# A two-layer graph network on one core: coefficients behind the first group's edge steps, targets' rows normalized by VectorE in a new order, and x1's rows in x's buffers

**Profiler page.** One profiled execution on the slowest core, in us unless ns is written; L12 is line 12 of the kernel. 1 busy time (PEld: TensorE's weight loads), 2 busy tenths in 40 slices (PEclk: granted clock), 3 DMA queues, 4 the chain that ended last, 5 costly groups with the idle time before them and its releaser, 6 DMA issues.

```text
span 1550.6 us, 25824 instructions
## 1 busy us (share of the span) xinstructions
PE 1207.5 (78%) x5882; PEld 846.9 (55%) x5882; DVE 1197.1 (77%) x3160; ACT 948.6 (61%) x3701; POOL 946.9 (61%) x713
## 2 busy tenths in 40 slices
PE   2778878776777777776774899999996778887875
PEld 2667767665666566655663466666664334443332
DVE  4887887778777877778774799999996667867764
ACT  2766666688888888888884467667764112222211
POOL 6878778777766655544412644444531788888883
PEclk9876676788887888788887899999998889988987
DMA  5565554355555555555546588788887577767762
GB/s 122 104 98 101 96 101 95 82 149 140 146 142 149 142 143 148 140 144 137 149 115 197 172 275 274 263 264 272 277 269 239 158 230 269 218 215 230 237 228 54
DMA packets 198418, 270.73 MB, mean 175 GB/s; under 512 B 54003, under 2 KB 159467, under 8 KB 191965
## 3 DMA queue, kind: packets, MB, share of 16 engines
q1 hardware_dynamic: 130844, 110.68, 28.0%
q10 hardware_dynamic: 21120, 127.25, 23.5%
q0 software_dynamic: 46400, 32.22, 10.0%
HBM read 191.99 MB, written 77.97 MB: 174 GB/s over the span
## 4 chain that ended last, share of the span: by engine, by line
PE 30%; ACT 21%; issue 13%; POOL 12%; DVE 12%; DMA 9%; SPq 2%; ACTq 1%; DVEq 0%; POOLq 0%
PE bank L1008 9%; PE bank L880 8%; ACT sq_d L676 8%; POOL out L630 6%; POOL gat L639 5%; PE bank L864 5%; PE bank L869 5%; DMA xin<-in_x 4%; ACT ne L685 3%; PE bank L874 2%; DVE zd L1134 2%; ACT sq_e L676 2%; ACT mv_d L669 2%; ACT nd L685 2%; ACT fd L697 2%
## 5 line engine op out<-in xcount | busy, mean ns | idle before, releaser
L1008 PE MATMUL bank<-scaled,wt 128*128 128x500 f32 x800 | 388.8, 606 | 13.5 <-DVE scaled L1332 13.5
L552 POOL DMA_INDIRECT gat<-in_x,gidx x200 | 250.6, 1253 | 188.3 <-DVE x1e L1291 119.2
L864 PE MATMUL bank<-ident,nd 125*128 125x125 f32 x1200 | 223.8, 317 | 142.8 <-DVE nd L1129 123.6
L676 ACT ACTIVATE sq_d<-bank 125x128 bf16<-125x128 f32 x800 | 209.3, 276 | 148.2 <-PE bank L880 137.1
L552 POOL DMA_INDIRECT gat<-tab,sidx x100 | 158.3, 1583 | 205.8 <-PE bank L864 129.0
L1332 DVE TENSOR_TENSOR scaled<-fe,coefb 128x1000 f32<-128x1000 f32 x200 | 237.5, 1195 | 40.2 <-PE bank L1008 22.1
L864 PEld LDWEIGHTS bank<-ident,nd 125*128 125x128 f32 x1200 | 155.3, 161 | 206.7 <-DVE nd L1129 109.7
L676 ACT ACTIVATE sq_e<-bank 125x128 bf16<-125x128 f32 x300 | 77.5, 268 | 233.6 <-PE bank L869 231.3
L1008 PEld LDWEIGHTS bank<-scaled,wt 128*128 128x128 f32 x800 | 142.5, 198 | 122.9 <-issue 87.7
L639 POOL DMA_INDIRECT gat<-tab,sidx x100 | 133.4, 1334 | 77.4 <-DMA tab<-ye 47.2
L697 ACT ACTIVATE fd<-bank,ln 128x500 f32<-128x500 f32 x200 | 151.9, 760 | 35.5 <-PE bank L864 35.0
(11 more groups left out here) (137 smaller groups left out, 2128.8 us busy)
## 6 DMA issues: line engine op xcount, KB each, us to landing
coefb<-coef_dram ACTq DMA_DIRECT2D x50, 2000.0 KB
xin<-in_x ACTq DMA_DIRECT2D x96, 250.0 KB
out<-outr SPq DMA_DIRECT2D x100, 224.0 KB
own_dram<-fo SPq DMA_DIRECT2D x50, 250.0 KB, 2.1
own<-own_dram SPq DMA_DIRECT2D x50, 250.0 KB
tab<-ne SPq DMA_DIRECT2D x50, 224.0 KB
tab<-ye SPq DMA_DIRECT2D x50, 224.0 KB
x_dram<-x1e SPq DMA_DIRECT2D x25, 224.0 KB
```

The source lines that it names most:

```text
L552: pool.indirect_dma_start(out=gat[:, q, j0 + j, :], out_offset=None, in_=tab, in_offset=bass.IndirectOffsetOnAxis(ap=idx[:, i, j:j + 1], a ...
L676: t = nc.scalar.activation(sq[:, j, :], b[0:P, j * D:(j + 1) * D], ACT.Square, accum_out=mv[:, j, SUM:SUM + 1])
L864: t = nc.tensor.transpose(b[:, j * P:(j + 1) * P], rows[:, j, :], ident[0:P, 0:P])
L1008: nc.tensor.matmul(msg_bank[q][:, 0:GE], wt[:, l, 1 + b, :], scaled[:, b % NS, :], start=(b == 0), stop=(b == B1 - 1)).then_inc(m_mm, 1)
```

**Old kernel.**

| what | value |
|---|---|
| median of 3 runs | 1558.91 us (1552.19 to 1563.58) |
| the profiled execution | 1552.38 us, its span 1550.6 us |
| granted TensorE clock, mean | 0.86 |
| busy: PE, DVE, ACT, POOL | 78%, 77%, 61%, 61% |
| chain that ended last: PE, ACT, issue, POOL, DVE, DMA | 30%, 21%, 13%, 12%, 12%, 9% |

**Computes.**

```python
h  = relu(layernorm(x))
# x1: per relation r of the first four: segment sums of (h @ Ws[r] + bs[r])[src] over dst,
#     divided by the count; 32 columns of each relation side by side
x1 = x + concat_r(agg_r / clip(deg_r, 1))[:, :128]
h  = relu(layernorm(x1))
# twice (layer 1, layer 2), 16 relations from 8 basis matrices:
#   W = einsum('rb,bio->rio', comp, weight)
#   m = (h @ W[et])[src] / max(count of the edge's (type, dst), 1)
#   h = leaky(layernorm(segment_sum(m, dst) + h @ root + bias) * g + b)
out = x1 + h
```

**Modification.** The flips of counts on TensorE, and the coefficients on VectorE, come after the first group's edge steps. The targets' rows `ne2` are normalized by VectorE (subtract the mean, multiply by the inverse deviation) and no longer by ScalarE; with this comes another `ORDER_A`. x1's rows in stage C lie in the four buffers of `xin`, which are loaded after the last dense item.

```diff
-        x1b = sb("x1b", [P, 2, TG, D])
+        x1b = xin
-        ORDER_A = steps_in("G0 E0 Z0 X0 Y0 L0 X1 E1 Z1 Z2 Y1 X2 Y2 Z3 G1 Y3 Z4 X3 E2 Y4 E3 Z5 X4 G2 "
-                           "I0 X5 Z6 Y5 X6 I1 G3 E4 Z0' Z1' L5 Z2' Y0' E5 X0' L6 G4 Z3' E6 X1' Y1' G5 X2' "
-                           "Z4' X3' Y2' G6 Y3' Z5' X4' L7 E7 G7 Y4' E8 X5' Y5' Z6' X6'")
+        ORDER_A = steps_in("L0 Z2 E0 Y2 X0 L5 Z1 G0 X2 Z0 E1 Y1 X1 X4 L6 Y0 E2 X3 Y3 Z3 E3 X5 G1 Y4 Y5 E4 Z5 G3 "
+                           "X6 Z0' E6 G2 Z4 X0' G4 I0 E5 Z6 Z1' Z2' X1' Y2' G6 X2' G5 Y0' X4' L7 Y1' E7 X3' "
+                           "Z3' Z5' Y5' Y3' Z4' Y4' X6' E8 Z6' I1 X5' G7")
 # sync engine, stage C
+            sp.wait_ge(d_out, NI)
             load_x1(0, 0)
-            def pass_c(i, k, q):
+            def pass_c(i, k, q, four):
                 if not is_last(i):
                     sp.wait_ge(m_own, i + NG)
                     load_own(own2_dram, i + 1, 1 - q)
-                    reuse(sp, st_out[1 - q], 16 * TG * (k + q))
-                    load_x1(i + 1, 1 - q)
+                    f, b = of_four(four, 1)
+                    reuse(sp, st_out[b], 16 * TG * f)
+                    load_x1(i + 1, b)
 # gpsimd
-                        in_=x1b[:, q, j, :], in_offset=None, bounds_check=N - 1, oob_is_err=False,
-                    ).then_inc(st_out[q], 16)
+                        in_=x1b[:, i % NX, j, :], in_offset=None, bounds_check=N - 1, oob_is_err=False,
+                    ).then_inc(st_out[i % NX], 16)
 # scalar, stage A
-                    elif (kind, j) == ("G", 5):
-                        reuse(act, st_nt, MOVED * i)
-                        normalize(ne2, x1e, mv_t, t_rs, n, t_norm)
 # tensor
-            pe.wait_ge(bwd_ready, 1)
-            nc.tensor.matmul(E3[0:NT, 0:P], cnt_b[:, :], anti[0:P, 0:P], ...)
-            pe.wait_ge(flip_saved, 1)
-            nc.tensor.matmul(E3[0:P, 128:128 + NT], flip[:, :], anti_t[:, :], ...)
             for j in range(9):
                 edges(j, (0, 0, 0))
+            (the same four lines here)
 # vector
             own_step(v.reciprocal(rdeg[:, :, :], rdeg[:, :, :]))
+            for j in range(3, 9):
+                edges(j, (0, 0, 0))
             dve.wait_ge(cnt_flipped, 1)
             ...
             own_step(v.tensor_tensor(coef[:, :, :], ...))
-            for j in range(3, 9):
-                edges(j, (0, 0, 0))
 # vector, stage A
                     elif (kind, j) == ("G", 4):
-                        scale_and_shift(mv_t, t_sd, n, t_rs)
+                        inverse(mv_t, t_sd, n, t_rs)
+                    elif (kind, j) == ("G", 5):
+                        dve.wait_ge(t_rs, n)
+                        reuse(dve, st_nt, MOVED * i)
+                        reuse(dve, t_hT, i)
+                        for t_ in range(TG):
+                            t = v.tensor_scalar(ne2[:, t_, :], x1e[:, t_, :], mv_t[:, t_, MEAN:MEAN + 1],
+                                                mv_t[:, t_, INV:INV + 1], ALU.subtract, ALU.mult)
+                        t.then_inc(t_norm, 1)
 # vector, stage C
-                    dve.wait_ge(ld_x1[q], (k + 1) * MOVED)
-                    v.tensor_tensor(x1b[:, q, :, :], x1b[:, q, :, :], rows4(E2), ALU.add).then_inc(m_out, 1)
+                    f, b = of_four(four, 0)
+                    dve.wait_ge(ld_x1[b], (f + 1) * MOVED)
+                    v.tensor_tensor(x1b[:, b, :, :], x1b[:, b, :, :], rows4(E2), ALU.add).then_inc(m_out, 1)
```

More of the change, by code:

```diff
@@ L214, in gnn_kernel @@
         ld_e = [sem("ld_e0"), sem("ld_e1")]
-        ld_x1 = [sem("ld_x10"), sem("ld_x11")]
+        ld_x1 = [sem(f"ld_x1{b}") for b in range(NX)]
         s_var, s_sd, s_rs = sem("s_var"), sem("s_sd"), sem("s_rs")
@@ L234, in gnn_kernel @@
         st_zn, st_z = sem("st_zn"), sem("st_z")
-        st_out = [sem("st_out0"), sem("st_out1")]
+        st_out = [sem(f"st_out{b}") for b in range(NX)]
         block = ctx.enter_context(nc.Block())
@@ L332, in message_group, with of_four @@
             return ahead2(i, k, q) if kind == "N" else ahead(i, k, q)
+        def of_four(four, d):
+            f, c = four
+            return (f + (c + d) // NX if c + d >= NX else f, (c + d) % NX)
         def gathered(b):
@@ L502, in _, with load_x1 @@
             each_four(sp, pass_b, 2, 7)
-            def load_x1(i, q):
+            def load_x1(i, b):
                 rows = rows_of(x1_dram, 0, i)
-                sp.dma_start(x1b[0:WIDE, q, :, :], rows[0:WIDE]).then_inc(ld_x1[q], 16)
-                sp.dma_start(x1b[WIDE:P, q, :, :], rows[WIDE:P]).then_inc(ld_x1[q], 16)
+                sp.dma_start(x1b[0:WIDE, b, :, :], rows[0:WIDE]).then_inc(ld_x1[b], 16)
+                sp.dma_start(x1b[WIDE:P, b, :, :], rows[WIDE:P]).then_inc(ld_x1[b], 16)
             sp.wait_ge(st_z, 16 * NG)
@@ L519, in pass_c @@
                     load_own(own2_dram, i + 1, 1 - q)
-                    reuse(sp, st_out[1 - q], 16 * TG * (k + q))
-                    load_x1(i + 1, 1 - q)
-            each_group(sp, pass_c)
+                    f, b = of_four(four, 1)
+                    reuse(sp, st_out[b], 16 * TG * f)
+                    load_x1(i + 1, b)
+            each_four(sp, pass_c, 4, 1)
         @block.gpsimd
@@ L656, in _ @@
             every_group(pass_c)
-            for q in range(2):
-                pool.wait_ge(st_out[q], 16 * TG * uses(q))
+            for b in range(NX):
+                pool.wait_ge(st_out[b], 16 * TG * ((NG + NX - 1 - b) // NX))
         @block.scalar
@@ L935, in _ @@
             each_four(pe, pass_p, 4, 1)
-            pe.wait_ge(bwd_ready, 1)
-            nc.tensor.matmul(E3[0:NT, 0:P], cnt_b[:, :], anti[0:P, 0:P], start=True, stop=True).then_inc(cnt_flipped, 1)
-            pe.wait_ge(flip_saved, 1)
-            nc.tensor.matmul(E3[0:P, 128:128 + NT], flip[:, :], anti_t[:, :], start=True, stop=True).then_inc(cnt_flipped, 1)
             def edges(j, group):
@@ L961, in _ @@
                 edges(j, (0, 0, 0))
+            pe.wait_ge(bwd_ready, 1)
+            nc.tensor.matmul(E3[0:NT, 0:P], cnt_b[:, :], anti[0:P, 0:P], start=True, stop=True).then_inc(cnt_flipped, 1)
+            pe.wait_ge(flip_saved, 1)
+            nc.tensor.matmul(E3[0:P, 128:128 + NT], flip[:, :], anti_t[:, :], start=True, stop=True).then_inc(cnt_flipped, 1)
             def pass_a(i, k, q):
@@ L1343, in add_up, with edge_rows @@
                 v.tensor_copy(carry[:, l:l + 1], agg[:, q, GE - 1:GE]).then_inc(carried, 1)
-            def edge_rows(x_, i, k, q, l):
+            def edge_rows(x_, i, four, l):
                 j, n = x_[1], i + 1 + l * NG
@@ L1348, in edge_rows @@
                     dve.wait_ge(m_own, n)
-                    v.scalar_tensor_tensor(total[:, :], own_bank[:, 0:GE], bcol[:, l:l + 1], agg[:, q, :],
+                    v.scalar_tensor_tensor(total[:, :], own_bank[:, 0:GE], bcol[:, l:l + 1], agg[:, four[1] % 2, :],
                                            ALU.add, ALU.add).then_inc(m_sum, 1)
@@ L1369, in two_halves, with one @@
                     messages(x_, (1, 0, 1), l)
-                def one(i, k, q, four=None):
+                def one(i, k, q, four):
                     for x_ in order:
@@ L1377, in one @@
                         elif x_[0] == "U":
-                            edge_rows(x_, i, k, q, l)
+                            edge_rows(x_, i, four, l)
                         elif x_[0] == "V":
                             add_up(i, q, l)
[L1381 to L1384, removed]
+                each_four(dve, one, 2, 7)
             dve.wait_ge(st_zs, MOVED * NG)
```

**After the run.** The edit saved 3.0% of the run time.

| | before | after |
|---|---|---|
| median of 4 runs | 1559.28 us (1552.19 to 1563.58) | 1510.45 us (1505.67 to 1518.47) |
| the profiled execution | 1552.38 us, span 1550.6 us | 1518.47 us, span 1516.7 us |

The ratio is 0.9702, 95% interval 0.9665 to 0.974: 3% faster.

The account below looks back on a forecast made before the run. The prediction took ScalarE to bound the second stage and GpSimd's sequence of scatters and gathers the last. Its terms summed as 1558.9 - 30 - 20 - 2 = 1507 us, between 1478 us and 1536 us.

Parts of the forecast that it names:

- One of its three terms, 30 us: Second stage: 1.2 us a group comes off over 25 groups by relieving ScalarE of four activations, 30 us.
- another, 20 us: Last stage: four x1 buffers end the stalls and the last groups come closer together, 20 us.
- the third, 2 us: Ahead of the second stage: coefficients moved behind the first group's message let ScalarE and TensorE go on earlier, 2 us.
- ScalarE's load: Second stage: ScalarE sets the pace, and losing four activations leaves it 17.5 us of work a group.
- the 1.95 us forecast: Second stage: four activations of 486 ns taken from ScalarE, 1.95 us a group, or 49 us if all came back.
- The 1.2 us counted for it: Second stage: gain a group counted below 1.95 us, for the chain through VectorE and TensorE and for new waits.
- VectorE's load: Second stage: with four added passes and one small step less, VectorE ends near 16.5 us a group, under ScalarE.
- the unchanged share of idle time: Second stage: with the idle share as it is, the new order would give all 1.95 us a group back.
- The prediction's own counter-case: Second stage: new order puts VectorE's rows between TensorE and ScalarE, 1.5 us a group longer, about 1575 us; slower: 0.05.
- the step by which two buffers stall GpSimd in every group and four end it: Last stage: with two x1 buffers, scatter drain and reload delay the addition and stall GpSimd; four buffers end this.
- GpSimd's stalls: Last stage: GpSimd loses up to 20.8 us to stalls that two x1 buffers cause.
- The pace, 13.2 us a group of eight indirect DMAs: Last stage: GpSimd's four scatters and four gathers, about 1.35 us each plus 0.30 us of issue, take 13.2 us; this stays.

**Why the prediction came out as it did.**

The time was right: 1507 us forecast, 1510.45 us measured, 3% faster than before. That it came so close is in part luck. One of its three terms, 30 us, was near for a reason that was told incompletely; another, 20 us, was two to four times its real size; and the third, 2 us, doesn't show. In the traces the three places gave 35.4 + 5.1 + 0.3 = 40.8 us, where 52 us were forecast.

**The main cause.** The gain comes from the second stage, which fell from 520.7 us to 485.3 us over 24 groups (21.70 us to 20.22 us each) at the same granted TensorE clock. It takes both halves of the change. Moving the targets' rows from ScalarE to VectorE with the old order gave nothing: 22.00 us a group. The new order with the rows still on ScalarE gave 21.31 us, at a granted clock of 0.91 against 0.84 before. Both gave 20.22 us. What joins them is where VectorE does its new 1.1 us: each engine works through its list in sequence, and in the old list that work came after a stretch of 3.1 us in which VectorE sat idle for ScalarE's root, and ahead of steps that ScalarE and TensorE needed. With the old list and only these two steps moved into the idle stretch, a group took 20.49 us, and the kernel 0.9737 of the time before, against 0.9702 for the whole change. The new order is another list that does without the long idle stretch: VectorE's wait for ScalarE's roots of the dense rows fell from 32.5 us to 5.0 us in 200 us.

**The second stage was forecast at 30 us, from ScalarE's load.** 35.4 us were measured. ScalarE's load was foreseen at 17.5 us a group and measured at 17.4 us, but its terms don't give that: 175.3 us in 200 are 19.1 us in 21.8 us, and less the 1.95 us forecast that is 17.2 us. The 1.95 us are four times the 486 ns of one activation; the same row has 14.8 us busy for 36 of them, 1.64 us a group, since activations in sequence overlap. So 1.64 us was all that could come off ScalarE's work, and 1.48 us a group came off the time. The 1.2 us counted for it were a discount that no row gave. VectorE's load was not foreseen: the prediction had it end near 16.5 us and stay under ScalarE's, but it had 16.8 us before, and got 0.7 us more, so it ends at 17.5 us, level with ScalarE. That was an error of addition more than of a price: four passes took 1.1 us together, 0.28 us each, where well under 0.3 us was forecast. The premise that failed is that the unchanged share of idle time would follow from the load; with the old order ScalarE's idle time went from 24.7 us to 39.8 us in 200 us, and ate everything. The prediction's own counter-case (VectorE's rows between the engines, at 1.5 us a group) names the thing that the old order does; there it cost 0.3 us against before, and 1.5 us against the rows' place in the idle stretch.

A pass over 128 columns took 343 ns by itself (0.28 us in a row of four, which overlap) and one over 400 columns 360 ns, so a pass over a third of the columns did not cost a third. (The long one runs once a kernel: 353 ns to 360 ns in four of the traces, 565 ns to 781 ns in the other four.) The Trainium skill, VectorE: DVE Perf Modes, in its section on the TRN2 errata, says that SBUF-source instructions pay a fixed extra latency and that many small tiles pay it for each tile; the two durations agree with that.

**The last stage was forecast at 20 us.** The traces of the pair show 5.1 us. With two buffers put back the kernel was 0.6% or 9.5 us slower, by ratios whose intervals overlap, with 313.4 us from first to last scatter against 301.9 us to 307.6 us in five runs with four. What failed is the step by which two buffers stall GpSimd in every group and four end it. GpSimd's stalls were counted whole, 20.8 us, but before the change 4.2 us of them stood ahead of the first scatter and 16.2 us ahead of the last three groups' scatters. In the 280.4 us between, it never waited longer than its usual 0.3 us, with two buffers as with four. Of the 20.8 us, 13.2 us are still there with four buffers, 11.2 us of them in the last three groups, where no gathers are left and GpSimd waits for VectorE's additions. That the last stalls are shorter with four buffers (7.3 us to 11.5 us in five traces, against 16.2 us and 17.9 us in two with two buffers) is shown; by which wait they get shorter is not. TensorE's 45.0 us of waits for its own rows did vanish, and bought little, because TensorE was not what the stage waited for. The pace, 13.2 us a group of eight indirect DMAs, was read rightly: with one scatter of four left out the stage fell by 32.6 us, 32.0 us of it up to the same point of TensorE's and VectorE's work, with GpSimd's instructions and their 0.3 us gaps filling the time either way. The Trainium skill, Perfetto Trace Analysis, in the section on what DMA-bound means, describes a bound on the DMA sequencer, where the issuing engine's track is solid and shows the making of descriptors, not the data's movement. The trace agrees as to the solid track: after the first scatter GpSimd's only idle time beside the 0.3 us between instructions is 11.2 us, all in the last three groups, at a DMA share of 0.74 up to 1476 us. What GpSimd does within an instruction no run here shows.

**The coefficients were forecast at 2 us.** The first group's message did start 9.3 us after the last copy of counts, where it was 11.6 us, but the stage's first `fo` came 34.7 us after it, and 35.0 us before: what goes ahead of the coefficients only moves them, and VectorE's next steps start behind them. This part was not run by itself. The 0.3 us are less than traces differ by: in the six other kernels with the coefficients behind the first group's steps this stretch took 33.9 us to 37.8 us.

**Left open.** Up to the last copy of counts, where no line of the program's steps differs, the changed kernel needed 284.4 us and the kernel before 278.4 us in the profiled runs; the changed kernels tried had 280.3 us to 283.2 us. Whether the 6 us are chance can't be said from one trace of before. The medians' 48.8 us against 33.9 us of the traces leave 15 us that no stage is charged with. And how the 35.4 us of the second stage divide between the moved rows and the rest of the new order is known only for the old list, where the place alone was worth 36.3 us.

**What to carry to other kernels.**

Where engines walk a fixed list, moving an operation to a less loaded engine is worth what its new place in that engine's list makes of it: look for the receiving engine's idle stretch in the timeline, check that the inputs are ready by then, and put it there; the sum of busy times only says what is possible. Before crediting removed waits, ask whether the waiting engine paces the stage: some 50 us of TensorE's waits were worth 5 us to 9 us, since GpSimd's sequence set the pace. And sort an engine's stalls by where they lie before pricing them: here 20.4 us of a row's 20.8 us, which seemed to speak of every group, lay at the two ends of the stage. Where instructions of one kind run in sequence, price them by the group's busy time and not by the count times the mean, as they overlap: 14.8 us for 36 activations of 486 ns.

**What the runs showed of the hardware.**

An indirect DMA occupied GpSimd for 1.34 us (scatters) and 1.38 us (gathers) on the mean in the last stage, with 0.3 us to the next one; leaving out one in eight shortened the stage by its share, 1.63 us for each of 20 groups, at a granted TensorE clock that rose from 0.93 (up to 1476 us) to 0.99 (up to 1440 us) in the denser stage. The granted clock also differs between executions of like kernels: 0.83 and 0.90 in the same 200 us of the second stage, with 20.22 us and 19.90 us a group, so a stage's time should be compared only beside its clock. Four executions of the changed kernel itself took 1518.47 us at a mean clock of 0.860, 1512.07 us at 0.862, 1508.84 us at 0.863 and 1505.67 us at 0.868.

Four instructions in sequence take less than four times one: 1.64 us for ScalarE's activations over 125x128 values of 486 ns each, and 1.1 us for VectorE's passes of 343 ns each.
